# Turning the next pair's h in 32x32 blocks on VectorE, with DMAs between the partitions

**Trace summary.** One profiled execution on the slowest core, in us unless ns is written; L12 is line 12 of the kernel. 1 busy time (PEld: TensorE's weight loads), 2 busy tenths in 40 slices (PEclk: granted clock), 3 DMA queues, 4 the chain that ended last, 5 costly groups with the idle time before them and its releaser, 6 DMA issues.

```text
span 820.8 us, 12650 instructions
## 1 busy us (share of the span) xinstructions
PE 809.4 (99%) x3980; PEld 675.4 (82%) x3980; DVE 605.5 (74%) x1681; ACT 397.5 (48%) x706; POOL 253.4 (31%) x295
## 2 busy tenths in 40 slices
PE   8999999999999999999999999999999999999996
PEld 7888888888888888888888888888888888888884
DVE  4846868777786777777677777767777776777666
ACT  4735364453536445353644535364453536445452
POOL 1001051523315152331614323161432416133433
PEclk9999999999999999999999999999999999999999
DMA  8101003020020203002030200202020020201002
GB/s 282 52 1 52 1 1 103 2 103 0 32 70 0 102 0 102 0 24 78 0 102 0 102 0 13 89 0 102 0 91 12 2 100 0 102 0 51 1 1 104
DMA packets 22323, 38.53 MB, mean 47 GB/s; under 512 B 2464, under 2 KB 4768, under 8 KB 22304
## 3 DMA queue, kind: packets, MB, share of 16 engines
q1 hardware_dynamic: 22016, 37.76, 13.5%
q10 hardware_dynamic: 288, 0.52, 0.2%
HBM read 21.50 MB, written 16.78 MB: 47 GB/s over the span
## 4 chain that ended last, share of the span: by engine, by line
PE 95%; DVE 2%; ACT 1%; issue 0%; DVEq 0%; POOL 0%; POOLq 0%
PE ring L259 38%; PE gram L259 21%; PE ring L335 9%; PE gram L335 5%; PE gram L337 4%; PE ring L337 4%; PE gram L363 3%; PE gram L315 2%; PE rows L371 2%; PE gram L418 2%; PE gram L291 1%; PE ring L315 1%; DVE st L786 1%; PE rows L526 0%; PE ring L280 0%
## 5 line engine op out<-in xcount | busy, mean ns | idle before, releaser
L610 ACT ACTIVATE q_sb<-gram 128x512 f32<-128x512 f32 x64 | 38.0, 594 | 159.0 <-PE gram L259 159.0
L259 PE MATMUL ring<-w_vo_hi,hT_hi 128*128 128x512 f32 x256 | 104.1, 406 | 0.0
L259 PE MATMUL ring<-w_vo_half,hT_lo 128*128 128x512 f32 x256 | 100.4, 392 | 0.0
L259 PE MATMUL ring<-w_vo_lo,hT_hi 128*128 128x512 f32 x256 | 100.3, 392 | 0.0
L259 PE MATMUL gram<-y_hi,hT_hi 128*128 128x512 f32 x256 | 99.7, 389 | 0.0
L259 PE MATMUL gram<-y_hi,hT_lo 128*128 128x512 f32 x256 | 99.7, 389 | 0.0
L259 PE MATMUL gram<-y_lo,hT_hi 128*128 128x512 f32 x256 | 99.6, 389 | 0.0
L567 ACT ACTIVATE y_hi<-ring 128x512 fp32r<-128x512 f32 x86 | 51.3, 598 | 81.9 <-PE ring L337 71.8
L1161 POOL COPY x<-x_in 128x512 f32<-128x512 f32 x60 | 36.7, 614 | 157.2 <-DMA out<-x 156.5
L764 DVE TENSOR_TENSOR y_lo<-ring,y_hi 128x512 fp32r<-128x512 f32 x86 | 58.9, 686 | 34.5 <-ACT y_hi L567 34.3
L1129 POOL TENSOR_SCALAR c_ve<-mv 128x4 f32<-128x4 f32 (+1 forms) x17 | 4.3, 251 | 256.0 <-DVE mv L797 255.9
(11 more groups left out here) (219 smaller groups left out, 1920.5 us busy)
## 6 DMA issues: line engine op xcount, KB each, us to landing
x_in<-in_x SPq DMA_DIRECT2D x64, 256.0 KB, 3.0
out<-x SPq DMA_DIRECT2D x58, 256.0 KB, 2.0
kernels<-in_w_lang_t SPq DMA_DIRECT2D x2, 512.0 KB, 4.8
x<-in_w_grav_t SPq DMA_DIRECT2D x2, 512.0 KB, 6.7
x_in<-in_w_v SPq DMA_DIRECT2D x1, 1024.0 KB, 9.9
q_sb<-in_w_o_t SPq DMA_DIRECT2D x1, 1024.0 KB, 12.0
out<-x_in SPq DMA_DIRECT2D x4, 256.0 KB, 3.6
out<-x ACTq DMA_DIRECT2D x2, 256.0 KB, 3.8
```

The source lines that it names most:

```text
L259: mm = pe.matmul(dst, lhs(a, t), rhs(b, t), start=(t == 0 and (a, b) == passes[0]), stop=(t == terms - 1 and (a, b) == passes[-1]))
L610: act.activation(q_sb[:, c, :], GRAMS[c], ACT.Copy).then_inc(S["q_copied"], 1)
```

**Starting point.**

| | before |
|---|---|
| median of 3 runs | 822.41 us (822.24 to 822.56) |
| the profiled execution | 822.51 us, span 820.8 us |
| TensorE matmul (PE) busy | 809.4 us, 99% |
| TensorE weight load (PEld) busy | 675.4 us, 82% |
| VectorE (DVE) busy | 605.5 us, 74% |
| ScalarE (ACT) busy | 397.5 us, 48% |
| GpSimd (POOL) busy | 253.4 us, 31% |
| chain that ended last | PE 95%, DVE 2%, ACT 1% |
| granted clock of TensorE, mean | 0.998 |
| DMA | 38.53 MB, mean 47 GB/s |

**Computes.**

```python
h = relu(layernorm(x))
z_l, z_g, v = h @ W_lang.T, h @ W_grav.T, h @ W_V.T
zn  = z_l / norm(z_l)
A_l = relu(zn @ zn.T) * not_eye
A_g = exp(-dist2(z_g, z_g) / (2 sigma**2)) * not_eye
K   = w_l * row_stochastic(A_l * adj) + (1 - w_l) * row_stochastic(A_g * adj)
x   = x + (K @ v) @ W_O.T
h   = relu(layernorm(x))
x   = x + einsum('bnf,nm->bmf', h, adj * adj) + bias
```

**Modification.** The turn of h for every pair but the first leaves TensorE. ScalarE normalises x in place in `x_next`; VectorE turns each chunk in 32x32 blocks into `blocks`; sixteen DMAs a pair carry the blocks to their partitions, into the low slot of hT; ScalarE halves from there, VectorE makes the low part in place, both by quarters of the rows. For this x is loaded by quarters, so that partition 32a + j of chunk c holds row 128a + 32c + j. The residual's x is loaded a second time from memory, into `x1`, and GpSimd's copy goes. hT and the high part of y share two buffers that swap roles from pair to pair. The order of work on VectorE and ScalarE changes around the statistics, the h1 split, the halving and the Gaussian sums; projecting y now begins after all four quarters are halved. The last pair's x is loaded again for its own residual.

```diff
-        TURNS_AND_OUTPUTS = [("hT_lo", 0), ("hT_lo", 1), ("out_ready", 0), ("hT_lo", 2), ("out_ready", 1), ("hT_lo", 3),
-                             ("out_ready", 2), ("out_ready", 3)]
-        H_TURNED = {0: (gram[0][0], 0), 1: (gram[0][1], 0), 3: (gram[1][0], 1)}
-        PLACES += [place for place in TURNS_AND_OUTPUTS if place[0] != "hT_lo" or place[1] not in H_TURNED]
+        PLACES += [("out_ready", j) for j in range(4)]
...
-        hT = hi_lo("hT", [P, DC, C * P])
-        y = hi_lo("y", [P, 2, DC, C * P])
+        turns = [sb(f"turns{i}", [P, 2, DC, C * P], F32R) for i in range(2)]
+        y_low = sb("y_low", [P, 2, DC, C * P], F32R)
+        hT_of = [[turns[par][:, a] for a in range(2)] for par in range(2)]
+        y_of = [[turns[1 - par][:], y_low[:]] for par in range(2)]
...
+            def load_by_quarters(p):
+                for a in range(C):
+                    sp.dma_start(x_next[a * Q:(a + 1) * Q, :, :], x_quarters[p][a]).then_inc(S[f"ld_x_{a}"], 16)
+            def load_rows(p):
+                for c in range(C):
+                    after(sp, f"st_out_{c}", 16, p, 16)
+                    sp.dma_start(x1[:, c, :], x_pairs[p][:, c, :]).then_inc(S[f"ld_r_{c}"], 16)
+            def move_blocks(p, par):
+                after(sp, "turned", C, p - 1, C)
+                after(sp, "mm_q", C, p - 1, C)
+                for a in range(C):
+                    for b in range(C):
+                        sp.dma_start(f(hT_of[par][1])[b * Q:(b + 1) * Q, :, a * P:(a + 1) * P],
+                                     turned_blocks[a * Q:(a + 1) * Q, b::C].rearrange("p m c j -> p m (c j)")
+                                     ).then_inc(S[f"moved_{a}"], 16)
...
             def one_pair(p, par, first=False):
+                if first:
+                    sp.wait_ge(S["h_ready"], C)
+                else:
+                    after(sp, "turned", C, p - 1, C)
+                load_by_quarters(p + 1)
+                if not first:
+                    load_rows(p - 1)
+                move_blocks(p + 1, 1 - par)
                 if not first:
                     for c in range(C):
-                        after(sp, "x_moved", C, p - 1, c + 1)
-                        load(p + 1, 1 - par, c)
-                    for c in range(C):
                         store(p - 1, c)
...
-                for name, j in TURNS_AND_OUTPUTS:
-                    if name == "hT_lo":
-                        turn_h_chunk(p, j)
-                    elif not first:
+                if not first:
+                    for j in range(C):
                         convolve(p, j, passes)
...
+            def halve(p, par, quarters):
+                for a in quarters:
+                    rows_a = slice(a * P, (a + 1) * P)
+                    after(act, f"moved_{a}", 16 * C, p - 1, 16 * C)
+                    act.activation(hT_of[par][0][:, :, rows_a], f(hT_of[par][1])[:, :, rows_a], ACT.Copy,
+                                   scale=0.5).then_inc(S["hT_hi"], 1)
...
                     copy_q(p, (0,))
-                    normalise_h1(p - 1)
-                    copy_q(p, (1, 2, 3))
-                normalise_h(p + 1, 1 - par)
+                    normalise_h(p + 1, (0, 1))
+                    copy_q(p, (1,))
+                    normalise_h(p + 1, (2, 3))
+                    normalise_h1(p - 1, (0,))
+                    copy_q(p, (2,))
+                    normalise_h1(p - 1, (1, 2))
+                    copy_q(p, (3,))
+                    normalise_h1(p - 1, (3,))
...
                 split_hi(p, "mm_v", "v_lo", v[0], "v_hi", (1,))
+                halve(p + 1, 1 - par, (0, 1))
                 gauss(p, 0)
                 gauss(p, 1)
-                split_hi(p, "mm_v", "v_lo", v[0], "v_hi", (2, 3))
-                halve(p + 1, "mm_t", lambda j: ring_bank("hT_lo", j))
+                split_hi(p, "mm_v", "v_lo", v[0], "v_hi", (2,))
+                halve(p + 1, 1 - par, (2, 3))
+                split_hi(p, "mm_v", "v_lo", v[0], "v_hi", (3,))
...
+            def turn_blocks(p):
+                for c in range(C):
+                    after(dve, "h_ready", C, p, c + 1)
+                    dve.transpose(turned_blocks[:, :, c, :], x_next[:, c, :].rearrange("p (b i) -> p b i", i=Q)).then_inc(S["turned"], 1)
...
-                    residual(q)
+                    for c in range(C):
+                        residual(q, (c,), statistics_too=False)
+                        load_statistics(p + 1, (c,))
+                    mean_variance(p + 1, st0, mv0, "stat0", "var0")
+                    residual_statistics(q, (0, 1))
+                    shift(p + 1, mv0, rs0, nm0, "rstd0", "norm0")
+                    residual_statistics(q, (2, 3))
                     mean_variance(q, st1, mv1, "stat1", "var1")
-                    load_statistics(p + 1, 1 - par, range(C))
+                    turn_blocks(p + 1)
                     shift(q, mv1, rs1, nm1, "rstd1", "norm1")
-                    mean_variance(p + 1, st0, mv0, "stat0", "var0")
                     split_h1(q, (0, 1))
-                    shift(p + 1, mv0, rs0, nm0, "rstd0", "norm0")
-                    split_h1(q, (2, 3))
                 diagonals(p, 0)
                 diagonals(p, 1)
                 mask_cosine(p, 0)
                 mask_cosine(p, 1)
+                if not first:
+                    split_h1(q, (2, 3))
...
                 factor_l(p)
+                twice_rest(p + 1, 1 - par, (0, 1))
                 split_lo(p, "v_hi", "v_lo", v, "v_lo", (2,))
+                twice_rest(p + 1, 1 - par, (2, 3))
+                split_lo(p, "v_hi", "v_lo", v, "v_lo", (3,))
+                if not first:
+                    finish(q)
                 sum_gauss(p, 0)
-                split_lo(p, "v_hi", "v_lo", v, "v_lo", (3,))
-                for name, j in TURNS_AND_OUTPUTS:
-                    if name == "hT_lo":
-                        twice_rest(p + 1, lambda j: ring_bank("hT_lo", j), (j,))
-                    elif not first:
-                        finish(q, (j,))
...
-            def move_x(q, par):
-                for c in range(C):
-                    after(pool, f"st_out_{c}", 16, q, 16)
-                    if c == 0:
-                        after(pool, "h_ready", C, q, C)
-                    standing_alone(pool)
-                    pool.tensor_copy(x1[:, c, :], x_in[par][:, c, :]).then_inc(S["x_moved"], 1)
...
-                if not first:
-                    move_x(q, 1 - par)
-                    rstd(q, mv1, ve1, rs1, "var1", "rstd1")
                 rstd_twice(p + 1)
                 if not first:
+                    rstd(q, mv1, ve1, rs1, "var1", "rstd1")
                     affine_h1(pool, q)
```

More of the change, by code:

```diff
@@ L28, in adjacency_block @@
     x_pairs = x.rearrange("(p g) (k r) d -> p r (g k) d", g=GP, r=P)
+    Q = 32
+    x_quarters = x.rearrange("(p g) (k c j) d -> p (g k) j c d", g=GP, k=NC, j=Q)
     out_pairs = out.rearrange("(p g) (k r) d -> p r (g k) d", g=GP, r=P)
@@ L50, in adjacency_block @@
         PLACES = [(name, j) for name in ("yl_lo", "yg_lo", "x1_ready", "v_lo") for j in range(4)]
-        TURNS_AND_OUTPUTS = [("hT_lo", 0), ("hT_lo", 1), ("out_ready", 0), ("hT_lo", 2), ("out_ready", 1), ("hT_lo", 3),
-                             ("out_ready", 2), ("out_ready", 3)]
-        H_TURNED = {0: (gram[0][0], 0), 1: (gram[0][1], 0), 3: (gram[1][0], 1)}
-        PLACES += [place for place in TURNS_AND_OUTPUTS if place[0] != "hT_lo" or place[1] not in H_TURNED]
-        Y_SPARE = {("yl_lo", 3): (gram[1][1], ("hT_lo", DC, 0, DC)), ("yg_lo", 1): (gram[0][1], ("hT_lo", DC, 0, 2)),
+        PLACES += [("out_ready", j) for j in range(4)]
+        Y_SPARE = {("yl_lo", 3): (gram[1][1], ("hT_lo", DC, 0, DC)),
                    ("yg_lo", 3): (gram[1][1], ("yl_lo", DC, 0, DC))}
@@ L114, in adjacency_block @@
         raw_v, raw_o = x_in[1], q_sb
-        wn = [[y[a][:, kind] for a in range(2)] for kind in range(2)]
+        wn = [[y_of[0][a][:, kind] for a in range(2)] for kind in range(2)]
         wv_s, wo_s = v, h1s
-        names = """wait_carrier ld_x_0 ld_x_1 ld_x_2 ld_x_3 x_moved ld_adj ld_small ld_l_0 ld_l_1
+        names = """wait_carrier ld_x_0 ld_x_1 ld_x_2 ld_x_3 ld_r_0 ld_r_1 ld_r_2 ld_r_3 ld_last ld_adj ld_small ld_l_0 ld_l_1
             ld_g_0 ld_g_1 ld_bias ld_wv ld_wo st_out_0 st_out_1 st_out_2 st_out_3
@@ L183, in adjacency_block @@
         last_rn = [rows[:, 0, :], gram[0][1][:, 1, :]]
-        x_last, out_last = x_in[LAST % 2], x_in[1 - LAST % 2]
-        h_last, h1s_last = q_sb, [y[a][:, 0] for a in range(2)]
+        x_last, out_last = x_next, blocks
+        h_last, h1s_last = q_sb, [y_of[LAST % 2][a][:, 0] for a in range(2)]
         def is_last(q):
@@ L242, in last_pair @@
                 before = LAST - 1
+                load_rows(before)
+                after(sp, "turned", C, before, C)
+                for c in range(C):
+                    sp.dma_start(x_last[:, c, :], x_pairs[LAST][:, c, :]).then_inc(S["ld_last"], 16)
```

(167 more changed lines are left out.)

31 lines of the change are left out of this document (13 added, 18 removed).

**Forecast.** TensorE, busy 99% of the span, was taken to bound the kernel; 1.76 us a pair off its queue, fifteen times, gives 26 us, hence 796 us; with waits of up to 4 us possible, 797.5 us was predicted, range 794 to 806.

**After the run.** New time over old: 1.0247, so slower.

The changed kernel took 842.92 us (median, 840.73 to 843.69), the kernel before 822.33 us beside it: ratio 1.0247, 95% interval 1.0234 to 1.026. It is slower by 20.6 us; 797.5 us had been forecast.

The account below looks back on a forecast made before the run.

Parts of the forecast that it names:

- what comes off TensorE's queue comes off the end, as long as no other engine makes it wait instead: Whole kernel: TensorE, busy 99% of the span, bounds it, so work removed there shortens the total: 26 us.
- The saving: TensorE, each pair but the first: turns of h and slower product steps behind them go, 1.76 us a pair.
- The lateness of the last v rest: VectorE, end of a pair: rest some 0.5 us later, TensorE waiting 0 to 0.3 us a pair, up to 4 us.
- The DMAs' slack: Between the last gram product and the halving: the DMAs have over 8 us; loads of x have a whole pair.
- The block turn: VectorE, four added a pair: each estimated at 0.69 us, like a full pass over 128x512; 2.8 us a pair.
- the strongest way to the other side: Block turns take several times 0.69 us; v rests late, TensorE waits 2.5 us a pair; about 833 us; slower 0.05.

**Why the prediction was wrong.**

It forecast 797.5 us, and the kernel took 842.92 us against 822.33 before. **The main cause: VectorE's loop no longer kept its code.** The loop holds two pairs a turn and makes seven turns, so VectorE jumps back six times. The change lengthened that loop from 271 to 295 instructions (counted in the built program) and moved its place, so that its code was loaded again on every turn, and at each of the six jumps VectorE stood still for some 4.9 us (29.5 us in six waits). It also moved the Gaussian sums to the end of a pair, straight in front of the jump, where VectorE's slack had been. A pair behind a jump lasted 51.19 us in the mean, another 47.66: TensorE lost 3.5 us a turn, 21 us in all. With the changed kernel's loop merely moved, by 64 empty instructions ahead of it, the time was 821.46 us and no code was loaded in the loop. The kernel before, lengthened by empty instructions only, loaded code on every turn and took 826.98 us; with its Gaussian sums also put last it took 843.3 us, without one block turn, while its pairs without a jump stayed at 48.17 us. So both together make the price: the reload, and no slack where it falls. That the last total comes so near the change's is partly chance: there the jumps cost 20 us and nothing else moved, in the changed kernel 21 us with smaller gains and losses beside them.

**The step that failed: "what comes off TensorE's queue comes off the end, as long as no other engine makes it wait instead".** The forecast priced such waits at 0 to 4 us in all, and it checked the condition by VectorE's work in steady state alone: its busy share, its wait before the last v rest. What the jump costs, 21 us, was not in the sum at all. The kernel before gave no sign of it: its thirteen pairs behind the first of the loop lasted 48.17 to 48.18 us each, with a jump or without.

**The saving was about right.** The forecast took 1.76 us a pair off TensorE. With the loop moved and the second half of the h1 split put behind the distances a pair lasted 46.56 us instead of 48.17, 1.61 us less, and the kernel took 805.45 us.

**The lateness of the last v rest was mis-sized.** The forecast said 0.5 us later and a wait of 0 to 0.3 us a pair. The rest came 1.4 us later (2.23 us behind the last v product instead of 0.83), and TensorE waited for it 0.6 us in each of fourteen pairs. The forecast had looked at the passes for hT in front of that rest. It named the move of half the h1 split behind the mirrored products too, but at no price. With those passes moved on, behind the distances, and the loop kept in place, a pair lasted 1.10 us less and the kernel gained 16.0 us (821.46 to 805.45), although the passes for hT stayed where they were. Where the change had put them, right in front of the distances and beside GpSimd's adds of the bias, the two h1 passes took 2.37 us instead of 1.28. How much of the 1.10 us is this slowness and how much the order, and that the delay runs through the distances and ScalarE's clamp to the v rests, is argued from the order of the work; no run shows it alone.

**The DMAs' slack held in the loop, not in pair 0.** The forecast gave them over 8 us between the last gram product and the halving. Sixteen issues take 10.3 to 11.8 us in one queue, but the halving takes them by quarters: in the loop ScalarE waited for them once, 0.17 us. In pair 0, where the blocks were ready only at 67.9 us, TensorE idled 4.33 us and then ran for most of 7 us at the lower clock, 1.2 GHz (granted clock 0.58 in the mean). Pair 0 ended 3.96 us later than before, and pair 1 lasted 1.80 us longer. This is read from the trace; no run took it away.

**The block turn was sized well, and the strongest way to the other side was the wrong one.** One was put at 0.69 us and took 0.71. The forecast feared a turn of several times that, with some 833 us; the time went there by another way.

Added up, where TensorE begins the last pair's first y product: 3.96 (pair 0) + 1.80 (pair 1) + 6 x 3.53 (pairs behind a jump against those without, 51.19 less 47.66) - 13 x 0.52 (what all pairs behind pair 1 gained, 48.18 less 47.66) = 20.2 us, and the traces have 774.19 us after and 754.01 before, 20.2 us apart.

**What to carry to other kernels.**

Before work is added to an engine's loop, look whether the queue of code loads is silent inside the loop, and what the engine does at the jump back. A short stretch of slack there hid most of a reload here, all but 0.6 to 1.0 us a turn; the same reload cost 3.4 us a turn once that slack was used. If an idle time named "issue" comes once per turn together with code loads inside the loop, move the loop's code with empty instructions ahead of it before anything else is blamed. Passes that are moved should also be checked for who works beside them: two passes of 1.3 us took 2.4 us next to another engine's adds.

**What the runs showed of the hardware.**

Whether a loop keeps its code depends on where it lies, not on its length alone: a VectorE loop of 295 instructions was loaded anew on every turn at one place (25 packets of 8 KB between 232 and 700 us) and not once, in the same stretch, 64 instructions later. The Trainium skill, "Runtime: NRT & Kernel Launch", section "Instruction fetch mechanics", says that a taken branch to code outside the window that is held forces a DMA fetch before execution goes on; the trace agrees, with 4.79 us of idle time at a jump and two packets of code in that time. The same section gives most engines room for 512 instructions, in two blocks of 256: by the first figure alone this loop would have fitted, by the blocks a loop of 295 can touch two of them or three. The runs show that the place decided; which blocks it lay in they do not show, and the packets for VectorE's code were 8 KB, half of such a block.

Making code longer, by 64 empty instructions ahead of the loop, made this kernel 21.5 us faster. Where the code was loaded anew, the idle time at a jump was between 3.2 and 5.2 us for VectorE, shortest in the kernel before with the longer loop and longest in the changed kernel.
